# Rounding in two steps and float32 rope tables in an eight-core attention and feed-forward kernel

## The chip, the cores and the metric

The kernel runs on the 8 cores of one Trainium2 chip. Each core computes one of the 8 batch elements with the same program; the cores don't talk to one another. The metric is the device time in microseconds of the slowest core.

## The reference

For each batch element `x` (2048 tokens of 2048 numbers, float32) the reference computes a layer norm, a causal attention on it, a feed-forward block with quantized weights and activations, and combines them:

```
xn = layernorm(x)
s  = attention(xn)            # 32 heads of 128, 8 key/value heads, rope, causal
g  = silu(ffn(xn))
y  = x + s * g

rope:       q*cos + rotate_half(q)*sin          (k the same)
ffn(x):     h = gelu(silu(bitlinear(x, w1) + b1)); h = layernorm(h)*g + b
            bitlinear(h, w2) + b2               # inner width 8192
bitlinear:  act_quant(rms_norm(x)) @ weight_quant(w)
act_quant:  scale = 127 / max|x| per token; clip(round(x*scale), -128, 127) / scale
weight_quant: ternary, scale from mean|w|
```

The rounding in `act_quant` is what the change touches in two places; the rope tables are what it touches in the third.

## The kernel before, in words

The kernel is written for the five engines by hand. A small class keeps a list of instructions for each engine; `b.do` (line 79) appends work and gives it an event, `b.wait` (line 39) makes an engine wait for one, `b.dma` (line 65) starts a transfer on a queue, with four semaphores in turn for SyncE's queue and four for GpSimd's: a transfer also waits for the fourth one before it. `b.barrier` (line 90) makes all engines and queues meet. Every engine runs its list in the written order.

The program goes through phases with a barrier behind each:

- Start (lines 180 to 205): constants, the causal mask, the identity and the two rope tables `cosTb_sb`, `ssTb_sb` of 128 x 2048 bf16 are loaded.
- Phase A (lines 207 to 366), 16 tiles of 128 tokens: SyncE loads `xld`; VectorE and ScalarE compute the layer norm into `xn32`; ScalarE makes a bf16 copy `xnbf`; VectorE finds the largest value and quantizes into `xqbf` (function `quant`, lines 296 to 314). TensorE transposes `xnbf` (line 322) in four groups of four, each emptied by ScalarE (line 332) before the next starts, and then `xqbf` (line 343) in the same manner (line 353). GpSimd's queue stores the quantized tile in `xq_sc`.
- P1kv and P2q: keys, values and queries, with rope on VectorE. P3flash: attention, with the ternary form of w1 made beside it. F1: the first feed-forward product, its results `h_sc` stored in float32. P4out: the attention's output product.
- Phase F2 (lines 1026 to 1256), 16 tiles of 128 tokens by 8192: `emit_m1(qt)` loads a tile of `h_sc`, applies Gelu into `ab2` (line 1090), takes statistics (line 1097) and normalizes (line 1147); `emit_m2(qt)` scales (line 1163, VectorE), adds the bias (line 1165, GpSimd), finds the largest value (line 1170), takes the sum of squares (line 1174), quantizes (function `quant2w`, lines 1192 to 1209), transposes (line 1222, TensorE, emptied by ScalarE at line 1233) and stores in `xq2_sc`. There are two of `ab2` and `xqt2`. The program emits `emit_m1(qt+1)` ahead of `emit_m2(qt)`. The Gelu of tile qt+1 waits for its load, for the quantization of tile qt-1 (`h_free`) and for the store of tile qt-1 (`st2_free`).
- M2: the second product, and the combination with x and s.

Rounding to a whole number is done by adding and subtracting 12582912 (MAGIC, 1.5 times 2 to the 23rd) in float32.

Of the kernel before, what the change touches and what calls it, by code (L numbers as in the profile page):

```python
# [7 lines left out]
F32 = mybir.dt.float32  # L8
BF16 = mybir.dt.bfloat16
AF = mybir.ActivationFunctionType  # L10
ALU = mybir.AluOpType
AX = mybir.AxisListType

MAGIC = 12582912.0
SC_ATT = 0.08838834764831845
NEG_HALF = -0.5
EPS = 1e-5
T, D, DI = 2048, 2048, 8192
# [91 lines left out]
def build_nc(debug=False, upto=99):  # L110
    nc = bass.Bass("TRN2", target_bir_lowering=False)
    b = B()

    def inp(name, shape, dtype=F32):
        return nc.dram_tensor(name, shape, dtype, kind="ExternalInput").ap()
# [7 lines left out]
    g2_h = inp("lng", [1, DI])  # L123
    bb2_h = inp("lnb", [1, DI])
    b2_h = inp("b2", [1, D])
    cosb_h = inp("cosTb", [128, T], BF16)
    sinb_h = inp("sinTb", [128, T], BF16)
    tri_h = inp("trimask", [128, 1024], BF16)
    id_h = inp("ident", [128, 128])
    y_h = nc.dram_tensor("y", [T, D], F32, kind="ExternalOutput").ap()  # L130
# [27 lines left out]
    e = ctx.enter_context  # L158
# [19 lines left out]
    b2cols = e(nc.sbuf_tensor("b2cols", [128, ND], F32))  # L178
    srow = e(nc.sbuf_tensor("srow_w", [1, 96], F32))
    wacc = e(nc.sbuf_tensor("wacc", [128, 8], F32))  # L180

    b.dma("sync", tri2b[:], tri_h[:, :])
    ev_idf = b.dma("sync", identf[:], id_h[:, :])

    def init_consts(v):
# [3 lines left out]
        v.memset(ones_bf[:], 1.0)  # L189
        v.memset(cpool[:, 0:1], SC_ATT)  # L190
        v.memset(cpool[:, 2:3], -1.0)
        return v.memset(cpool[:, 1:2], NEG_HALF)
    ev_cst = b.do("vector", init_consts, mark="dv")
    b.wait("vector", ev_idf)
    ev_idb = b.do("vector", lambda v: v.tensor_copy(identb[:], identf[:]),
                  mark="dv")
# [4 lines left out]
    er = rope_ctx.enter_context  # L201
    cosTb = er(nc.sbuf_tensor("cosTb_sb", [128, T], BF16))
    ssTb = er(nc.sbuf_tensor("ssTb_sb", [128, T], BF16))
    b.dma("sync", cosTb[:], cosb_h[:, :])
    b.dma("sync", ssTb[:], sinb_h[:, :])

    b.phase = "A"
    if upto >= 1:
        pa = ExitStack()
        ea = pa.enter_context  # L210
        xld = [ea(nc.sbuf_tensor(f"xld{j}", [128, D], F32)) for j in range(2)]
        xn32 = ea(nc.sbuf_tensor("xn32", [128, D], F32))
        tq32 = ea(nc.sbuf_tensor("tq32", [128, D], F32))
        xnbf = ea(nc.sbuf_tensor("xnbf", [128, D], BF16))
        xqbf = ea(nc.sbuf_tensor("xqbf", [128, D], BF16))
        xqst = ea(nc.sbuf_tensor("xqst", [128, D], BF16))
        trashA = ea(nc.sbuf_tensor("trashA", [128, D], BF16))
        stc = ea(nc.sbuf_tensor("stc", [128, 20], F32))
        pA_ps = ExitStack()
# [8 lines left out]
        for i in range(NT):  # L228
# [11 lines left out]
                mark="ac")  # L240
# [27 lines left out]
            def xnf(v, bu=buf):  # L268
# [17 lines left out]
                         mark="ac")  # L286
# [9 lines left out]
            def quant(v, i=i):  # L296
                v.tensor_mul(m1c[:, i:i + 1], stc[:, RST:RST + 1],
                             stc[:, MX:MX + 1])
                v.drain()
                v.tensor_scalar_max(m1c[:, i:i + 1], m1c[:, i:i + 1], EPS)  # L300
                v.drain()
                v.reciprocal(stc[:, RM:RM + 1], m1c[:, i:i + 1])
                v.drain()
                v.tensor_mul(stc[:, QS:QS + 1], stc[:, RST:RST + 1],
                             stc[:, RM:RM + 1])
                v.drain()
                v.tensor_scalar_mul(stc[:, QS:QS + 1], stc[:, QS:QS + 1],
                                    127.0)
                v.drain()
                v.tensor_scalar_mul(tq32[:], xn32[:], stc[:, QS:QS + 1])  # L310
                v.drain()
                return v.tensor_scalar(xqbf[:], tq32[:], MAGIC, MAGIC,
                                       ALU.add, ALU.subtract)
            ev_q = b.do("vector", quant, mark="dv")

            b.waits("tensor", [ev_xc, ev_idb])
# [198 lines left out]
    if upto >= 3:  # L515
# [19 lines left out]
        for half in range(2):  # L535
# [14 lines left out]
            for oc in range(8):  # L550
                for tb in range(2):
# [18 lines left out]
                    if half == 0:  # L570
                        ev_cp = b.do("vector", lambda v, ps=ps:
                                     v.tensor_copy(vstg[:], ps[:]),
                                     mark="dv")
# [56 lines left out]
    if upto >= 4:  # L630
# [22 lines left out]
        for qr in range(4):  # L653
            cast_evs = []
            for dc in range(ND):
# [9 lines left out]
                    mark="ac")  # L665
# [297 lines left out]
    if upto >= 7:  # L963
# [26 lines left out]
        for qt in range(NT):  # L990
            ab = abuf[qt % 2]
# [34 lines left out]
    if upto >= 8:  # L1026
        pg = ExitStack()
        eg = pg.enter_context
# [15 lines left out]
        for ri, dstt in ((0, gbc), (1, bbc)):  # L1044
            for ob in range(NOB):
# [105 lines left out]
        def emit_m2(qt):  # L1151
            j = qt % 2
            B0 = 17 * j
            ab = ab2[j]
            xq = xqt2[j]

            def C(i):
                return stq[:, B0 + i:B0 + i + 1]
            ev_zn = fstate["zn"][qt]
            b.waits("vector", [ev_zn])  # L1160
            ev_gmv = b.do("vector", lambda v, ab=ab: (
                v.drain(),
                v.tensor_mul(ab[:], ab[:], gbc[:]))[-1], mark="dv")
            b.waits("gpsimd", [ev_gmv, fstate["pool_prev"]])
            ev_gmp = b.do("gpsimd", lambda g, ab=ab: g.tensor_add(  # L1165
                ab[:], ab[:], bbc[:]), mark="gp")
            fstate["pool_prev"] = ev_gmp
            ev_gm = ev_gmp
            b.waits("vector", [ev_gmp])
            ev_mx = b.do("vector", lambda v, C=C, ab=ab: v.reduce_max(  # L1170
                C(T2c), ab[:], AX.X, apply_absolute_value=True), mark="dv")
            b.waits("scalar", [ev_gm, fstate["sq2_prev"]])
            ev_sq2 = b.do("scalar", lambda s, C=C, ab=ab, xq=xq:
                          s.activation(xq[:], ab[:], AF.Square,
                                       accum_out=C(SQ2)), mark="ac")
            fstate["sq2_prev"] = ev_sq2
            b.wait("vector", ev_sq2)

            def preR(v, C=C):
                v.tensor_scalar_mul(C(EXRc), C(SQ2), 1.0 / DI)  # L1180
                v.drain()
                return v.tensor_scalar_add(C(EXRc), C(EXRc), EPS)
            ev_pr = b.do("vector", preR, mark="dv")
            b.wait("scalar", ev_pr)
            ev_r2 = b.do("scalar", lambda s, C=C: (
                s.activation(C(LNRc), C(EXRc), AF.Ln),
                s.drain(),
                s.activation(C(RST2), C(LNRc), AF.Exp,
                             scale=NEG_HALF))[-1], mark="ac")
            b.waits("vector", [ev_r2, ev_mx])  # L1190

            def quant2w(v, qt=qt, C=C, ab=ab, xq=xq):
                v.tensor_mul(C(M2c), C(RST2), C(T2c))
                v.drain()
                v.tensor_scalar_max(C(M2c), C(M2c), EPS)
                v.drain()
                v.tensor_scalar(c2c[:, qt:qt + 1], C(M2c), wsc[:, 5:6],
                                1.0 / 127.0, ALU.mult, ALU.mult)
                v.reciprocal(C(RM2c), C(M2c))
                v.drain()  # L1200
                v.tensor_mul(C(QS2c), C(RST2), C(RM2c))
                v.drain()
                v.tensor_scalar_mul(C(QS2c), C(QS2c), 127.0)
                v.drain()
                v.tensor_scalar(ab[:], ab[:], C(QS2c), MAGIC, ALU.mult,
                                ALU.add)
                v.drain()
                return v.tensor_single_scalar(xq[:], ab[:], MAGIC,
                                              ALU.subtract)
            ev_q2 = b.do("vector", quant2w, mark="dv")  # L1210
            h_free[j] = ev_q2
            b.waits("tensor", [ev_q2, st2_free[j]])
            last_ev = None
            evx_prev = [None, None]
            for grp in range(NT):
                pt = pT3[grp % 2]

                def trx(t, grp=grp, pt=pt, xq=xq):
                    ins = None
                    for jj in range(4):  # L1220
                        oc = grp * 4 + jj
                        ins = t.transpose(pt[:, jj * 128:(jj + 1) * 128],  # L1222
                                          xq[:, oc * 128:(oc + 1) * 128],
                                          identb[:])
                    return ins
                b.wait("tensor", evx_prev[grp % 2])
                ev_t = b.do("tensor", trx, mark="pe")
                b.wait("scalar", ev_t)

                def evx(sc, grp=grp, pt=pt, xq=xq):  # L1230
                    dst = xq[:].rearrange("p (oc t) -> p oc t", oc=NOC)[
                        :, grp * 4:(grp + 1) * 4, :]
                    return sc.copy(dst, pt[:].rearrange(
                        "p (j t) -> p j t", j=4))
                last_ev = b.do("scalar", evx, mark="ac")
                evx_prev[grp % 2] = last_ev
            b.wait("gpsimd", last_ev)
            st2_free[j] = b.dma(
                "gpsimd",
                xq2_sc[:, :, qt * 128:(qt + 1) * 128].rearrange(  # L1240
                    "oc o t -> o oc t"),
                xqt2[j][:].rearrange("p (oc t) -> p oc t", oc=NOC))
# [11 lines left out]
    if upto >= 9:  # L1254
# [46 lines left out]
        for quar in range(4):  # L1301
# [11 lines left out]
            for j in range(4):  # L1313
# [7 lines left out]
                            mark="dv")  # L1321
# [197 lines left out]
```

How the kernel before makes its waits and increments, by code:

```python
        def f(e, sem=sem, val=val):  # L49
            e.wait_ge(self.semh[sem], val)
# [23 lines left out]
        def f(e, dst=dst, src=src, sem=sem):  # L74
            e.dma_start(out=dst, in_=src).then_inc(self.semh[sem], 16)
# [9 lines left out]
        def f(e, fn=fn, mark=mark):  # L85
            fn(e).then_inc(self.semh[mark], 1)
# [9 lines left out]
            def f(e):  # L96
                try:
                    e.drain()
                except Exception:
                    pass
                e.nop().then_inc(self.semh["bar"], 1)
# [2 lines left out]
            def f(e, tgt=tgt):  # L104
                e.wait_ge(self.semh["bar"], tgt)
# [1315 lines left out]
    def fin(g):  # L1421
        for s_ in ("dg0", "dg1", "dg2", "dg3"):
            g.wait_ge(b.semh[s_], b.cnt.get(s_, 0))
```

## Time and profile before

| | us |
|---|---|
| timed runs, median (lowest, highest) of 2 | 7594.67 (7562.12, 7627.22) |
| the profiled execution | 7541.48 |
| its span, slowest core (core 2) | 7539.7 |
| spans of the 8 cores | 7464.9 to 7539.7 |
| busy: TensorE matmuls | 4186.8 |
| busy: VectorE | 2208.4 |
| busy: ScalarE | 1974.7 |
| busy: GpSimd | 868.3 |

The profile is of one execution, on the core that took longest. The span runs from the first to the last instruction; the execution's own time is 1.8 us longer. Busy time is summed over the whole span, so an engine with a small share may still be the one that everything waits for in one stage. In the chain of waits each piece is what released the next, from the last instruction backwards.

### The profile page before, as it was taken

The page shows a single profiled execution, that of the slowest core. Times are in us where ns is not written, and L with a number is a line of the kernel's source. Part 1 is how long each engine was busy: PE and PEld are TensorE (multiplying, and loading weights), DVE is VectorE, ACT ScalarE, POOL GpSimd, SP SyncE. Part 2 cuts the span into 40 slices and gives each one's busy share as a digit, 9 for nine tenths or more (in the row PEclk, how much of TensorE's full clock was granted, in tenths as well). Part 3 has the DMA queues.
Part 4 walks back from the last instruction along what each step waited for, and adds up shares of the span by engine and source line. Part 5 has one row for each costly group of instructions (what it writes and reads, how often), then busy time and mean ns, then how long its engine had stood idle before and what let it go on. Part 6 is the DMA issues. An engine that isn't in the chain of part 4 may idle for free.

```text
span 7539.7 us, 51396 instructions; the slowest of 8 cores (7464.9 to 7539.7 us)
## 1 busy us (share of the span) xinstructions
PE 4186.8 (56%) x18473; PEld 1842.1 (24%) x18816; DVE 2208.4 (29%) x2155; ACT 1974.7 (26%) x2035; POOL 868.3 (12%) x606
## 2 busy tenths in 40 slices
PE   1167567533458887886667199500000001977976
PEld 1123223211123333332333044100000001433432
DVE  4411112354440003443445000244444443011111
ACT  4403434323346661111111300033333332000000
POOL 0000000001110000111222000022222222000000
PEclk9998878767779998998888599655555555988998
DMA  2211332485760005664777611122222223777876
GB/s 83 70 39 39 92 93 66 140 284 157 231 213 25 23 17 170 216 218 158 216 225 232 229 59 59 51 65 66 66 66 66 66 66 82 148 185 183 195 188 164
DMA packets 380545, 944.38 MB, mean 125 GB/s; under 512 B 50052, under 2 KB 279556, under 8 KB 347524
## 3 DMA queue, kind: packets, MB, share of 16 engines
q1 hardware_dynamic: 315720, 706.16, 32.5%
q0 software_dynamic: 64576, 234.92, 10.3%
q8 instruction: 154, 2.52, 0.1%
q14 instruction: 95, 0.78, 0.0%
HBM read 706.13 MB, written 234.88 MB: 125 GB/s over the span
## 4 chain that ended last, share of the span: by engine, by line
PE 44%; DMA 23%; DVE 12%; ACT 8%; POOL 4%; issue 4%; SPq 2%; DVEq 2%; POOLq 1%; ACTq 0%
PE pM L1376 10%; PE pF L928 8%; PE pO L1005 6%; POOL ab L1165 4%; DMA w1b<-w1t_sc 3%; DMA qbuf<-q_sc 3%; PE pA L682 3%; DMA xq_sc<-xqt 3%; PE pB L682 3%; DMA wstg<-wkvq 3%; DMA h_sc<-hsil 2%; DVE bnsF L1097 2%; DMA y<-ocb 2%; PE pA L559 2%; DMA w1t_sc<-tern 2%
## 5 line engine op out<-in xcount | busy, mean ns | idle before, releaser
L928 PE MATMUL pF<-w1b,xq1b 128*128 128x512 bf16 x4014 | 934.5, 394 | 304.5 <-DMA w1b<-w1t_sc 221.8
L1376 PE MATMUL pM<-x2q,w2b 128*128 128x512 bf16 x4008 | 905.4, 384 | 95.3 <-DMA w2b<-w2t_sc 89.9
L1222 PE MATMUL pT<-identb,xqt 128*128 128x128 bf16 x1024 | 136.9, 300 | 1363.0 <-DVE stq L1087 1199.0
L798 ACT ACTIVATE Pp<-pS 128x1024 bf16<-128x1024 f32 x544 | 549.8, 1022 | 662.4 <-PE pS L781 583.0
L928 PEld LDWEIGHTS pF<-w1b,xq1b 128*128 128x128 bf16 x4096 | 409.7, 101 | 830.4 <-issue 385.5
L1376 PEld LDWEIGHTS pM<-x2q,w2b 128*128 128x128 bf16 x4096 | 402.5, 99 | 574.7 <-issue 115.9
L1005 PE MATMUL pO<-woutb,abuf 128*128 128x512 bf16 x2007 | 441.7, 380 | 164.5 <-DMA abuf<-at_sc 162.1
L946 ACT ACTIVATE hsil<-htmp 128x512 f32<-128x512 f32 x256 | 161.3, 630 | 1069.5 <-DVE htmp L939 1067.4
L1222 PEld LDWEIGHTS pT<-identb,xqt 128*128 128x128 bf16 x1024 | 90.0, 128 | 1411.3 <-issue 1396.5
L776 PE MATMUL pS<-qbuf,k_fm 128*128 128x512 bf16 x525 | 216.7, 413 | 320.0 <-DMA qbuf<-q_sc 320.0
L939 DVE SCALAR_TENSOR_TENSOR htmp<-pF,c1c,b1bc 128x512 f32<-128x512 f32 x256 | 190.7, 750 | 640.4 <-PE pF L928 478.5
L682 PE MATMUL pA<-xn_fm,wres 128*128 128x512 bf16 x1004 | 233.5, 389 | 195.4 <-ACT wres L663 194.3
L808 PE MATMUL pAV<-Pp,v_km 128*128 128x512 bf16 x516 | 210.8, 409 | 223.5 <-DVE atile L845 191.0
L845 DVE TENSOR_TENSOR atile<-pAV,zr 128x1024 bf16<-128x1024 f32 x64 | 78.3, 1224 | 850.3 <-ACT zr L842 843.3
L1097 DVE BATCH_NORM_STATS2 bnsF<-ab 128x6 f32<-128x512 f32 x256 | 153.5, 678 | 542.2 <-ACT ab L1090 542.2
L1342 ACT ACTIVATE gb<-mtmp,b2cols 128x512 bf16<-128x512 f32 x64 | 46.2, 722 | 1004.4 <-DVE mtmp L1338 1004.4
L1005 PEld LDWEIGHTS pO<-woutb,abuf 128*128 128x128 bf16 x2048 | 200.7, 98 | 405.4 <-issue 165.1
L394 DVE TENSOR_REDUCE wacc<-wch 128x1 f32<-128x2048 f32 (+1 forms) x80 | 285.3, 3566 | 32.9 <-DMA wch<-w1T 25.8
L487 DVE SCALAR_TENSOR_TENSOR tern<-wch,wsc,tern 128x2048 bf16<-128x2048 f32 (+1 forms) x80 | 290.6, 3632 | 6.7 <-issue 0.9
L1165 POOL TENSOR_TENSOR ab<-ab,bbc 128x8192 f32<-128x8192 f32 x16 | 278.9, 17433 | 0.0
L75 POOL DMA_DIRECT2D h_sc<-hsil x256 | 152.7, 597 | 888.8 <-ACT hsil L946 850.6
L781 PE MATMUL pS<-qbuf,k_fm 128*128 128x512 bf16 x544 | 223.8, 411 | 26.6 <-DMA qbuf<-q_sc 25.7
(180 smaller groups left out, 5083.9 us busy)
## 6 DMA issues: line engine op xcount, KB each, us to landing
wch<-w1T SPq DMA_DIRECT2D x32, 4096.0 KB
wch<-w2T SPq DMA_DIRECT2D x128, 1024.0 KB
h_sc<-hsil POOLq DMA_DIRECT2D x256, 256.0 KB, 4.2
hbF<-h_sc SPq DMA_DIRECT2D x16, 4096.0 KB
wstg<-wkvq SPq DMA_DIRECT2D x96, 512.0 KB
w1t_sc<-tern POOLq DMA_DIRECT2D x16, 2048.0 KB, 25.5
w1b<-w1t_sc SPq DMA_DIRECT2D x16, 2048.0 KB
w2t_sc<-tern POOLq DMA_DIRECT2D x64, 512.0 KB, 9.1
```

The costliest lines, as they stand in the source:

```text
L394: v.tensor_reduce(wacc[:, 2 + wi:3 + wi], buf[:, 0:F], AX.X, ALU.add, apply_absolute_value=True)
L487: return v.scalar_tensor_tensor(tb[:, 0:F], buf[:, 0:F], wsc[:, 3 * wi:3 * wi + 1], tb[:, 0:F], ALU.is_gt, ALU.subtract)
L682: ins = t.matmul(ps[:, nb * 512:(nb + 1) * 512], wres2[:, dc * 1024 + oc * 128: dc * 1024 + (oc + 1) * 128], xn_fm[:, dc * T + tb * 1024 + ...
L776: t.matmul(pS[par][:, 0:512], k_fm[:, kvh0 * T + kt * 128: kvh0 * T + (kt + 1) * 128], qb[:, kvh0 * 512:(kvh0 + 1) * 512], start=True, sto ...
L781: ins = t.matmul(pS[par][:, 512:1024], k_fm[:, kvh1 * T + kt * 128: kvh1 * T + (kt + 1) * 128], qb[:, kvh1 * 512:(kvh1 + 1) * 512], start= ...
L798: s.activation(Pp[pp][:], pS[par][:], AF.Exp, scale=SC_ATT), mark="ac")
L928: ins = t.matmul(ps[:], xq1b[:, dc * T + qt * 128: dc * T + (qt + 1) * 128], wb_[:, dc * 512:(dc + 1) * 512], start=(dc == 0), stop=(dc == ...
L1005: ins = t.matmul(pO[par4][:, dpb * 512:(dpb + 1) * 512], ab[:, (h // 4) * 512 + (h % 4) * 128: (h // 4) * 512 + (h % 4 + 1) * 128], woutb[ ...
L1097: ins = v.bn_stats(bnsF[j][:, c_ * 6:(c_ + 1) * 6], ab[:, c_ * 512:(c_ + 1) * 512])
L1165: ev_gmp = b.do("gpsimd", lambda g, ab=ab: g.tensor_add(ab[:], ab[:], bbc[:]), mark="gp")
L1222: ins = t.transpose(pt[:, jj * 128:(jj + 1) * 128], xq[:, oc * 128:(oc + 1) * 128], identb[:])
L1376: ins = t.matmul(ps[:], wb2_[:, oc * 128:(oc + 1) * 128], x2q[:, oc * 512:(oc + 1) * 512], start=(oc == 0), stop=(oc == NOC - 1))
```

## The change

In three places.

Start: the rope tables come as float32 (1 MB each) into a scratch tile `tbl32`, VectorE converts them to the bf16 tables, and a barrier of all engines follows, after which the scratch is given up. VectorE also fills a small tile `fcol` with a 0 and a 1, worked out at run time.

Phase A: in place of one instruction that adds and subtracts MAGIC there are four: add and subtract M64 (1.5 times 2 to the 52nd) into a new tile `qqA`, multiply by `fcol[:, 1]`, add and subtract MAGIC, and add the two parts. In float32 the first part is 0 and the factor 1, so the values are the same as before.

F2: in place of two instructions over 8192 elements there are four chunks of 2048, each with five instructions of the same kind (scale, M64 pair, multiply by `fcol`, MAGIC pair, sum), with a drain behind each, and a new scratch tile `qFq`. Only behind the last of the 20 comes the event that TensorE and the next load wait for.

```diff
+    def init_fcol(v):
+        v.memset(fcol[:, 0:1], 0.5)
+        v.drain()
+        v.tensor_scalar(fcol[:, 0:1], fcol[:, 0:1], MAGIC, MAGIC, ALU.add,
+                        ALU.subtract)
+        v.drain()
+        v.tensor_scalar_mul(fcol[:, 0:1], fcol[:, 0:1], 2.0)
+        v.drain()
+        return v.tensor_scalar(fcol[:, 1:2], fcol[:, 0:1], -1.0, 1.0,
+                               ALU.mult, ALU.add)
+    b.do("vector", init_fcol, mark="dv")
...
-    b.dma("sync", cosTb[:], cosb_h[:, :])
-    b.dma("sync", ssTb[:], sinb_h[:, :])
+    tbl_ctx = ExitStack()
+    tbl32 = tbl_ctx.enter_context(
+        nc.sbuf_tensor("tbl32", [128, 2 * T], F32))
+    ev_t1 = b.dma("sync", tbl32[:, 0:T], cos_h[:, :])
+    ev_t2 = b.dma("sync", tbl32[:, T:2 * T], sin_h[:, :])
+    b.waits("vector", [ev_t1, ev_t2])
+    ev_tc = b.do("vector", lambda v: (
+        v.tensor_copy(cosTb[:], tbl32[:, 0:T]),
+        v.drain(),
+        v.tensor_copy(ssTb[:], tbl32[:, T:2 * T]))[-1], mark="dv")
+    b.barrier()
+    tbl_ctx.close()
...
                 v.tensor_scalar_mul(tq32[:], xn32[:], stc[:, QS:QS + 1])
                 v.drain()
-                return v.tensor_scalar(xqbf[:], tq32[:], MAGIC, MAGIC,
-                                       ALU.add, ALU.subtract)
+                v.tensor_scalar(qqA[:], tq32[:], M64, M64, ALU.add,
+                                ALU.subtract)
+                v.drain()
+                v.tensor_scalar_mul(tq32[:], tq32[:], fcol[:, 1:2])
+                v.drain()
+                v.tensor_scalar(tq32[:], tq32[:], MAGIC, MAGIC, ALU.add,
+                                ALU.subtract)
+                v.drain()
+                return v.tensor_tensor(xqbf[:], tq32[:], qqA[:], ALU.add)
...
-                v.tensor_scalar(ab[:], ab[:], C(QS2c), MAGIC, ALU.mult,
-                                ALU.add)
-                v.drain()
-                return v.tensor_single_scalar(xq[:], ab[:], MAGIC,
-                                              ALU.subtract)
+                v.drain()
+                for cq in range(4):
+                    sq = slice(cq * 2048, (cq + 1) * 2048)
+                    v.tensor_scalar_mul(ab[:, sq], ab[:, sq], C(QS2c))
+                    v.drain()
+                    v.tensor_scalar(qFq[:], ab[:, sq], M64, M64, ALU.add,
+                                    ALU.subtract)
+                    v.drain()
+                    v.tensor_scalar_mul(ab[:, sq], ab[:, sq], fcol[:, 1:2])
+                    v.drain()
+                    v.tensor_scalar(ab[:, sq], ab[:, sq], MAGIC, MAGIC,
+                                    ALU.add, ALU.subtract)
+                    v.drain()
+                    last = v.tensor_tensor(xq[:, sq], ab[:, sq], qFq[:],
+                                           ALU.add)
+                    v.drain()
+                return last
```

VectorE in F2, the end of one tile's quantization before; `xqt` is the quantized tile, the memsets belong to the next tile's statistics:

```order
L1201 TENSOR_TENSOR stq<-stq 128x1
L1203 TENSOR_SCALAR stq<-stq 128x1
L1205 TENSOR_SCALAR ab<-ab,stq 128x8192
L1208 TENSOR_SCALAR xqt<-ab 128x8192
L1086 MEMSET stq 128x1
L1087 MEMSET stq 128x1
L1097 BN_STATS bnsF<-ab 128x6 x16
```

The same place after, with the first of the four chunks and the beginning of the second; behind the fourth stand the two memsets and the `BN_STATS` as before:

```order
L1234 TENSOR_TENSOR stq<-stq 128x1
L1236 TENSOR_SCALAR stq<-stq 128x1
L1241 TENSOR_SCALAR ab<-ab,stq 128x2048
L1243 TENSOR_SCALAR qFq<-ab 128x2048
L1246 TENSOR_SCALAR ab<-ab,fcol 128x2048
L1248 TENSOR_SCALAR ab<-ab 128x2048
L1251 TENSOR_TENSOR xqt<-ab,qFq 128x2048
L1241 TENSOR_SCALAR ab<-ab,stq 128x2048
```

Nothing that was there has changed its place; two instructions of 8192 elements have become four times five of 2048.

VectorE in phase A before, from the last small scale instruction (line 307) to the next tile's first:

```order
L307 TENSOR_SCALAR stc<-stc 128x1
L310 TENSOR_SCALAR tq<-xn,stc 128x2048
L312 TENSOR_SCALAR xqbf<-tq 128x2048
L235 TENSOR_REDUCE stc<-xld 128x1
L236 MEMSET stc 128x1
```

And after:

```order
L332 TENSOR_SCALAR stc<-stc 128x1
L335 TENSOR_SCALAR tq<-xn,stc 128x2048
L337 TENSOR_SCALAR qqA<-tq 128x2048
L340 TENSOR_SCALAR tq<-tq,fcol 128x2048
L342 TENSOR_SCALAR tq<-tq 128x2048
L345 TENSOR_TENSOR xqbf<-tq,qqA 128x2048
L260 TENSOR_REDUCE stc<-xld 128x1
L261 MEMSET stc 128x1
```

Three instructions more stand between the quantization's start and the next tile's reduction.

SyncE's queue at the start before; the `NO_OP` belongs to a barrier:

```order
L75 DMA tri2b<-trimask 128x1024
L75 DMA identf<-ident 128x128
L75 DMA cosTb_sb<-cosTb 128x2048
L75 DMA ssTb_sb<-sinTb 128x2048
L75 DMA xld<-x 128x2048 x16
L101 NO_OP
```

And after:

```order
L76 DMA tri2b<-trimask 128x1024
L76 DMA identf<-ident 128x128
L76 DMA tbl<-cosT 128x2048
L76 DMA tbl<-sinT 128x2048
L102 NO_OP
L76 DMA xld<-x 128x2048 x16
L102 NO_OP
```

The x tiles stand behind a barrier now, and the two tables ahead of it have twice the bytes.

## Rows read from the trace of the kernel before

**Rows 1.** The page: busy time of VectorE, and the chain that ended last, by engine.
```profile
PE 4186.8 (56%) x18473; PEld 1842.1 (24%) x18816; DVE 2208.4 (29%) x2155; ACT 1974.7 (26%) x2035; POOL 868.3 (12%) x606
...
PE 44%; DMA 23%; DVE 12%; ACT 8%; POOL 4%; issue 4%; SPq 2%; DVEq 2%; POOLq 1%; ACTq 0%
```

**Rows 2.** Timeline of one tile of F2: start us, us, engine, line, what [idle before].
```profile
5360.83 2.83 POOL L75 DMA_DIRECT2D xq_sc<-xqt  x1 [32.50 <-ACT xqt L1233]
...
5377.05 7.03 ACT L1090 ACTIVATE ab<-hbF 128x8192 f32<-128x8192 f32 x1
...
5384.27 9.59 DVE L1097 BATCH_NORM_STATS2 bnsF<-ab 128x6 f32<-128x512 f32 x16 [35.89 <-ACT ab L1090]
...
5405.38 17.43 POOL L1165 TENSOR_TENSOR ab<-ab,bbc 128x8192 f32<-128x8192 f32 x1
...
5422.92 8.69 DVE L1170 TENSOR_REDUCE stq<-ab 128x1 f32<-128x8192 f32 x1 [18.02 <-POOL ab L1165]
...
5433.86 4.49 DVE L1205 TENSOR_SCALAR ab<-ab,stq 128x8192 f32<-128x8192 f32 x1
...
5455.31 2.82 POOL L75 DMA_DIRECT2D xq_sc<-xqt  x1 [32.50 <-ACT xqt L1233]
```

**Rows 3.** Chain that ended last, same stretch: start us, us, what.
```profile
5360.83 14.86 DMA xq_sc<-xqt
...
5438.42 4.43 DVE xqt L1208
...
5442.89 0.21 issue
5443.10 0.60 PE pT L1222 x4
```

**Rows 4.** Groups of VectorE by line and form: busy us, mean ns | idle before.
```profile
L1205 DVE TENSOR_SCALAR ab<-ab,stq 128x8192 f32<-128x8192 f32 x16 | 71.8, 4486 | 1.2
L1208 DVE TENSOR_SCALAR xqt<-ab 128x8192 bf16<-128x8192 f32 x16 | 70.8, 4427 | 1.2
L709 DVE TENSOR_TENSOR qstg<-a16q,b16q 128x1024 bf16<-128x1024 bf16 x64 | 44.3, 693 | 5.1 <-issue 0.4
...
L1405 DVE TENSOR_TENSOR ocb<-xcb,sg 128x2048 f32<-128x2048 f32 x16 | 36.7, 2293 | 1.6 <-issue 0.4
L1402 DVE TENSOR_TENSOR sg<-scb,gq 128x2048 f32<-128x2048 bf16 x16 | 36.7, 2292 | 32.5 <-DMA y<-ocb 31.3
...
L310 DVE TENSOR_SCALAR tq<-xn,stc 128x2048 f32<-128x2048 f32 x16 | 20.6, 1286 | 1.2
L312 DVE TENSOR_SCALAR xqbf<-tq 128x2048 bf16<-128x2048 f32 x16 | 19.6, 1227 | 1.2
```

**Rows 5.** Timeline of the second tile of phase A.
```profile
51.95 1.23 DVE L312 TENSOR_SCALAR xqbf<-tq 128x2048 bf16<-128x2048 f32 x1
...
53.98 0.59 ACT L332 COPY xn_fm<-pTA 128x512 bf16<-128x512 bf16 x1 [0.82 <-PE pTA L322]
...
54.96 0.58 PE L343 MATMUL pTA<-identb,xqbf 128*128 128x128 bf16 x4 [1.06 <-ACT xn_fm L332]
...
60.63 1.91 ACT L238 ACTIVATE trashA<-xld 128x2048 bf16<-128x2048 f32 x1
```

**Rows 6.** Chain at the start, and from phase A into the next phase.
```profile
4.60 9.18 DMA xld<-x
...
358.93 4.79 DMA xq_sc<-xqst
...
364.31 0.33 SPq L75
...
364.69 6.03 DMA wstg<-wkvq
```

**Rows 7.** Busy us (instructions) by engine in phase A and F2; PEclk, DMA share, GB/s.
```profile
14.00:355.00 341.00, 73.72 (x504) 43.73 (x504) 163.20 (x304) 147.10 (x239) 17.49 (x15) 1.00 0.23 68
4860.00:6375.00 1515.00, 136.92 (x1024) 89.95 (x1024) 617.11 (x622) 535.61 (x432) 430.26 (x64) 0.50 0.22 67
```

More of the change, by code:

```diff
@@ L14 @@
 MAGIC = 12582912.0
+M64 = 6755399441055744.0
 SC_ATT = 0.08838834764831845
@@ L125, in build_nc @@
     b2_h = inp("b2", [1, D])
-    cosb_h = inp("cosTb", [128, T], BF16)
-    sinb_h = inp("sinTb", [128, T], BF16)
+    cos_h = inp("cosT", [128, T])
+    sin_h = inp("sinT", [128, T])
     tri_h = inp("trimask", [128, 1024], BF16)
@@ L180, in build_nc @@
     wacc = e(nc.sbuf_tensor("wacc", [128, 8], F32))
+    fcol = e(nc.sbuf_tensor("fcol", [128, 2], F32))
     b.dma("sync", tri2b[:], tri_h[:, :])
@@ L216, in build_nc @@
         xqst = ea(nc.sbuf_tensor("xqst", [128, D], BF16))
+        qqA = ea(nc.sbuf_tensor("qqA", [128, D], F32))
         trashA = ea(nc.sbuf_tensor("trashA", [128, D], BF16))
@@ L1061, in build_nc @@
         bnt = eg(nc.sbuf_tensor("bnt", [128, 64], F32))
+        qFq = eg(nc.sbuf_tensor("qFq", [128, 2048], F32))
         ab2 = [eg(nc.sbuf_tensor(f"ab2{j}", [128, DI], F32))
@@ L1495 @@
     cosT, sinT = _rope_tables()
-    cosTb = cosT.astype(ml_dtypes.bfloat16)
-    sinTb = sinT.astype(ml_dtypes.bfloat16)
     base = np.where(np.arange(128)[:, None] > np.arange(128)[None, :],
@@ L1510 @@
             wkvq=wkvq, woutT=woutT, w1T=w1T, w2T=w2T, b1=b1, lng=lng,
-            lnb=lnb, b2=b2, cosTb=cosTb, sinTb=sinTb, trimask=trimask,
+            lnb=lnb, b2=b2, cosT=cosT, sinT=sinT, trimask=trimask,
             ident=ident))
```

## The prediction

> **What bounds the kernel now.** I read the page first: VectorE is busy for only 29% of the span, and the chain that ended last changes engine all the time, with 12% of it on DVE [rows 1]. What an added VectorE instruction costs depends on the stage it is in. The change puts VectorE work into three stages: the start, phase A (16 token tiles, the first stretch of rows 7) and phase F2 (16 token tiles, the second). For each I opened the timeline of one tile, then the chain.
>
> F2 is a ring with nothing beside it [rows 2]. One store of a finished tile begins on POOL at 5360.83 us and the next at 5455.31: 94.5 us a tile. In between the reader sees a single hand passing on: the store lands, only then ScalarE starts the Gelu of the tile after next (5377.05; it writes the buffers of the tile that was just stored), VectorE takes its statistics (5384.27), GpSimd adds the bias (5405.38, 17.43 us), VectorE takes the maximum (5422.92), then the two quantizing instructions (5433.86 and 5438.42), and TensorE starts the transposes at 5443.10, after which the next store goes. The chain of the same stretch says it from the other side: the store's 14.86 us stand in it whole, and from the end of the second quantizing instruction to the first transpose there is only the handing over, 0.21 us of it "issue" [rows 3]. DVE is idle more than half of this tile, but all its idle time lies before or after the quantization: the transposes wait for the last quantizing instruction, and the Gelu and its load for what comes after it.
>
> Phase A is different [rows 5]. In the second tile the quantized values are ready at 51.95 + 1.23 = 53.18 us, but ScalarE still empties the last group of the other transposes until 53.98 + 0.59 = 54.57, and the transposes of the quantized tile begin at 54.96; the other tiles have the same pattern. So the quantization has cover there.
>
> **The change part by part, F2.** Before, one tile is quantized by two instructions over 8192 elements, 4.486 and 4.427 us [rows 4], with a gap of 0.075 between them (1.2 us over 16): 8.99 us. After, there are four chunks of 2048 elements with five instructions each. Their prices at this size are in the same rows: float32 times a per-partition scalar 1.286 (L310), add and subtract of a constant 1.227 (L312, which writes bf16; the 8192 pair L1205 and L1208 shows that float32 output isn't dearer by more than the 0.06 which the scalar operand costs), float32 plus float32 2.293 (L1405). A chunk is 2 x 1.286 + 2 x 1.227 + 2.293 = 7.32 us; four are 29.28. Between 20 instructions lie 19 drains at 0.075, 1.43 us. Together 30.71 us, which is 21.72 more than before. Nothing lies beside it on the ring, so it comes 16 times: 347.5 us. The next tile's load is released by the same event as the transposes are, and so shifts with them. The bounds of the sum instruction: at its lowest the bf16 row L709 scaled, 0.693 us for 1024 elements, some 1.3 for 2048 (an estimate); at its highest 2.293. I take 2.293, because both inputs are float32 as in L1405. The in-place writes and the start at an offset in the row are not shown for this size; L1205 writes in place at full rate, so I charge nothing.
>
> These durations can be set against a rule. The Trainium skill, "VectorE: DVE Perf Modes", section "The TRN2 errata", prices an SBUF-to-SBUF instruction at 58 cycles plus the elements over the mode's factor, at 0.96 GHz. By it the 2048 instructions would be 1.13 and 2.19 us and the 8192 pair 4.33 each, so F2 would grow by an estimated 16 x 19.5 = 312 us. The rows show 1.227 to 1.286 and 2.293, so here the trace disagrees with that formula and the sum doesn't use it.
>
> **Phase A.** Before: 1.286 + 0.075 + 1.227 = 2.59 us. After: the same five instructions once, 7.32 us, and four gaps, 0.30: 7.62. That is 5.03 more. The cover: TensorE starts at 54.96; had it waited for VectorE alone it would have started about 0.25 us (the handing over seen in F2, 5442.85 to 5443.10) after 53.18. So 1.53 us are free. What is late next is the quantization itself; it then sets the start of the transposes, of the ScalarE copies behind them and of the next tile's Square, which is behind them on ScalarE. The next reduction (L235, 2.29 us) moves too, behind the quantization on VectorE, but the transposes and copies it runs beside take 5.7 us (54.96 to the next Square at 60.63), so it stays hidden. 5.03 - 1.53 = 3.5 us a tile, 56 us for 16. The bounds: 40 (sum instruction at half price) and 80 (no cover).
>
> **The start.** Before, the tables come as bf16 and nothing waits for them; the first x tile is asked for at 4.60 and there 9.18 us later, 13.78 [rows 6]. After, 2 MB of float32 come first, VectorE converts them, all engines meet at a barrier which also waits for these loads, and only then is x asked for. The tables in float32 are as many bytes as the bf16 tables and the x tile together, so they land by about 13.8 at the latest and I take 12.5, as they are issued without the wait that holds x until 4.60. Two conversions at 1.227 (bound: 2.29, one element at a time as in L1405) are 2.5 us, handing over 0.2, the barrier 0.6 (the one after phase A: store landed at 358.93 + 4.79 = 363.72, next load issued at 364.31). The load of 1 MB by itself isn't shown; the nearest rows are half a MB in 6.03 and 1 MB beside the tables in 9.18. I take 6.5. x lands at 22.3, 8.5 later. Ends: 3 and 15. The four instructions that fill fcol run while the tables are on their way; nothing waits.
>
> **The sum** is 347.5 + 56 + 8.5 = 412. Against the profiled execution of 7541.5 us this gives 7954. The two timed runs of before have a median of 7594.7, 53 us above the profiled one; what I add doesn't depend on that, so I forecast 7594.7 + 412 = 8007 us (rounded). All other stages have the same instructions.
>
> **Rivals.** First, the sum instruction runs at twice the rate since its output is bf16. For it: L709 with bf16 everywhere does. Against: L1402 with two bf16 inputs and float32 out takes 2.292 [rows 4], so the narrow type of one side isn't enough. It would take 1.07 us from each of 80 instructions, 85 us: 7921. Second, the four single-input instructions lose their fast rate (in-place pieces at offsets, or the scratch tile's place in memory): each 1.03 dearer, 4 x 80 x 1.03 = 330 us: 8337. Against it: all long single-input rows of the trace are at the fast rate, in place or not. Third, on the other side: the ring of F2 isn't closed, so that the idle VectorE time takes the longer quantization in. It would be so if the next Gelu could begin before the store has landed, and it would need 21.7 us of cover a tile. What speaks for it is the double buffer and 71% idle VectorE; against it, the Gelu starts within 1.4 us of the store's landing (5360.83 + 14.86 = 5375.69, then 5377.05). Then only phase A and the start remain: 7594.7 + 64.5 = 7659, not slower by what can be told.
>
> A word on TensorE: its granted clock is 0.50, the 1.2 GHz level, all through F2, and 1.00, 2.4 GHz, in phase A [rows 7], yet four transposes are about 0.6 us in both (5443.10 and 54.96) [rows 3, 5], so a lower clock in a longer phase A would cost nothing there.
>
> **How the numbers follow.** Forecast 0.87, first rival 0.06, second 0.05, third 0.02. The forecast's own spread: the start's -5 to +7, gaps that might be double (16 x 1.4 = 22), the two runs of before 32 to either side, and the 53 between profile and median. That gives 7940 to 8070. To 8 in 10, taking in the first rival at the low end, I give 7915 to 8080. A measurement of this kernel tells about 2%, 152 us, from no change: slower by more 0.97, within 0.02, faster by more 0.01 (nothing speaks for it).
>
> **What would show it.** In the changed profile: about 116.2 us from store to store in F2; 64 sum instructions at 2.29 us and 256 single-input ones at 1.23 to 1.29 there; VectorE busy 2208 + 16 x 20.4 + 16 x 4.8 + 2.5, some 2614 us; 3.5 us more a tile in phase A, with the transposes of the quantized tile waiting for VectorE; x landed near 22 us. A ring still at 94.5 us, or single-input pieces at 2.29, would make me wrong.

## The result and the profile after

The changed kernel takes 8062.8 us (median of 13 runs, 7935 to 8190) where the kernel before took 7632.4 us on the same occasions (median of 10). Some executions of either kernel are disturbed, with a lower clock on one die; the ratio without them is 1.056, with a 95% interval of 1.050 to 1.062. The forecast was 8007 us, a ratio of 8007 / 7594.7 = 1.054, slower. The measured ratio lies within 0.2% of it, and the median time 0.7% above 8007, inside the stated range. The interval is 0.6% to either side, so a part of that closeness is luck; the stages below are the stricter test.

The page of the changed kernel, with its span, the busy times, and the chain that ended last by engine, beside [rows 1]:

```profile
span 8018.6 us, 52127 instructions; the slowest of 8 cores (7916.8 to 8018.6 us)
...
PE 4275.3 (53%) x18473; PEld 1864.6 (23%) x18816; DVE 2615.2 (33%) x2497; ACT 1973.0 (25%) x2035; POOL 863.2 (11%) x606
...
PE 42%; DMA 21%; DVE 17%; ACT 8%; issue 4%; POOL 4%; DVEq 2%; SPq 1%; POOLq 1%; ACTq 0%
```

VectorE has gone from 2208.4 to 2615.2 us busy; the working of the prediction gave 2614. GpSimd and ScalarE are within 1%. DVE's share of the chain that ended last has gone from 12 to 17%: from some 905 us (12% of 7539.7) to some 1363 (17% of 8018.6). The shares are rounded to whole per cents, so the difference of 458 is good to about 80 us; the 407 us of added busy time fit into it whole.

One tile of F2, the timeline that answers to [rows 2]:

```profile
5597.69 2.83 POOL L76 DMA_DIRECT2D xq_sc<-xqt  x1 [54.55 <-ACT xqt L1278]
...
5613.90 7.03 ACT L1123 ACTIVATE ab<-hbF 128x8192 f32<-128x8192 f32 x1
...
5642.22 17.43 POOL L1198 TENSOR_TENSOR ab<-ab,bbc 128x8192 f32<-128x8192 f32 x1
...
5659.76 8.69 DVE L1203 TENSOR_REDUCE stq<-ab 128x1 f32<-128x8192 f32 x1 [18.03 <-POOL ab L1198]
...
5670.75 1.29 DVE L1241 TENSOR_SCALAR ab<-ab,stq 128x2048 f32<-128x2048 f32 x1
...
5699.18 2.29 DVE L1251 TENSOR_TENSOR xqt<-ab,qFq 128x2048 bf16<-128x2048 f32 x1
...
5701.72 1.01 PE L1267 MATMUL pT<-identb,xqt 128*128 128x128 bf16 x8 [105.33 <-DVE stq L1120]
...
5713.93 2.82 POOL L76 DMA_DIRECT2D xq_sc<-xqt  x1 [54.28 <-ACT xqt L1278]
```

From store to store it is 116.24 us, where it was 94.5. Everything up to the maximum (5659.76) stands as far behind the store as before, 62.07 against 62.09 us; then the quantization runs from 5670.75 to 5701.47, 30.7 us in place of 9.0, and the transposes begin 0.25 us behind it.

The VectorE groups of the new instructions (busy us, mean ns, idle before), beside [rows 4]:

```profile
L1251 DVE TENSOR_TENSOR xqt<-ab,qFq 128x2048 bf16<-128x2048 f32 x64 | 146.7, 2292 | 4.8
...
L1241 DVE TENSOR_SCALAR ab<-ab,stq 128x2048 f32<-128x2048 f32 x64 | 82.3, 1286 | 5.7
L1246 DVE TENSOR_SCALAR ab<-ab,fcol 128x2048 f32<-128x2048 f32 x64 | 82.3, 1286 | 5.0
L1243 DVE TENSOR_SCALAR qFq<-ab 128x2048 f32<-128x2048 f32 x64 | 78.5, 1227 | 4.9
L1248 DVE TENSOR_SCALAR ab<-ab 128x2048 f32<-128x2048 f32 x64 | 78.5, 1227 | 4.9
...
L345 DVE TENSOR_TENSOR xqbf<-tq,qqA 128x2048 bf16<-128x2048 f32 x16 | 36.7, 2291 | 1.2
```

The five instructions of F2 cost 1.286, 1.227, 1.286, 1.227 and 2.292 us: each is the price taken from a row of before at the same size, also when it writes in place and at an offset. The sum writes bf16 at the full 2.29, so its narrow output brings nothing.

Phase A, the second tile, beside [rows 5]:

```profile
66.63 0.58 ACT L364 COPY xn_fm<-pTA 128x512 bf16<-128x512 bf16 x1 [0.82 <-PE pTA L354]
...
68.57 2.29 DVE L345 TENSOR_TENSOR xqbf<-tq,qqA 128x2048 bf16<-128x2048 f32 x1
...
71.11 0.58 PE L375 MATMUL pTA<-identb,xqbf 128*128 128x128 bf16 x4 [4.57 <-DVE xqbf L345]
...
76.49 1.91 ACT L263 ACTIVATE trashA<-xld 128x2048 bf16<-128x2048 f32 x1
```

The last copy of the other transposes (66.63) ends at 67.21, and TensorE now waits for VectorE until 71.11. From there to the next Square it is 5.4 us, and the reduction which comes before that is hidden.

The start, beside [rows 6]:

```profile
13.57 1.23 DVE L225 CAST cosTb_sb<-tbl 128x2048 bf16<-128x2048 f32 x1 [9.11 <-DMA tbl<-sinT]
...
16.28 0.80 SPq L76 DMA_DIRECT2D xld<-x  x2
23.14 2.29 DVE L260 TENSOR_REDUCE stc<-xld 128x1 f32<-128x2048 f32 x1 [7.03 <-DMA xld<-x]
```

The conversions begin at 13.57, when the tables have landed; the first x tile is asked for at 16.28 and used at 23.14, where it was used at 13.92.

A ledger of core 2 in the two profiled executions, each stage between the first or last start of one instruction in it:

| stretch | before | after | difference | forecast |
|---|---|---|---|---|
| start to the first reduction of phase A | 13.9 | 23.1 | +9.2 | +8.5 |
| first to last reduction of phase A (15 tiles) | 315.5 | 369.7 | +54.2 | +52.5 |
| last reduction of A to the first Gelu group of F2 | 4542.9 | 4607.8 | +64.9 | +3.5 |
| F2, to the first matmul of M2 | 1540.7 | 1889.8 | +349.1 | +347.5 |
| M2 | 1126.7 | 1128.2 | +1.5 | 0 |

The third row holds the only difference that was not forecast, and no instruction of it was changed. It has the last tile of phase A (+3.6), and 94 us come from one product: on core 2 of this execution the attention's output product (the matmuls that write `pO`) ran at a lower granted clock. The windows of that stage, core 2 after, core 0 after (same program, same execution) and core 2 before (the columns are length, busy us of PE, PEld, DVE, ACT, POOL, then PEclk, DMA share, GB/s):

```profile
4340.00:4885.00 545.00, 535.70 (x2007) 223.03 (x2048) 36.66 (x16) 0.01 (x1) 8.56 (x16) 0.81 0.14 44
```
```profile
4368.00:4818.00 450.00, 444.95 (x2048) 200.97 (x2048) 36.66 (x16) 0.46 (x1) 8.42 (x16) 0.99 0.16 53
```
```profile
4308.00:4756.00 448.00, 441.71 (x2007) 200.74 (x2048) 36.66 (x16) 0.00 (x0) 8.57 (x16) 1.00 0.16 52
```

The same 2048 matmuls of core 0 took 445 us at a clock of 0.99; core 2's took 536 us at 0.81. TensorE was busy for 98 to 99% of the stretch in both. By their median matmul there, cores 2 and 3 of this execution have 437 ns and the other six 379. The rest of the stretch adds up to -33 us.

The other cores and runs tell whether the change does this. Over the eight cores, phase A's 15 tiles differ by 54.1 to 54.2 us between the two executions, F2 by 346 to 349 and the start by 6.5 to 10.8 (8.7 on average); the third row differs by anything from -12 to +113 (46 on average). Four of the experiments below (`no_f2`, `ring_open`, `chunk_events`, `after_open3`) have the changed start and phase A and the same instructions in this stretch: the mean of their cores there is 4522, 4507, 4502 and 4490 us, against 4506 before and 4552 in the changed kernel. (`f2_only` has 4546 and `one_more_ts` 4720, and both have cores whose output product took 485 to 552 us in place of 457.) So the third row is a scatter between executions and cores, and not an effect of the change. What sets the clock of a core in one execution isn't shown.

### The profile page after: what moved, and what is told of

Its sections match the earlier page's. It is cut to its first block, busy times and chain, and to the rows that moved or that the text cites. A ratio compares the mean times of both kernels' runs of the same rounds, so it can differ in the third digit from the quotient of the medians.

```text
span 8018.6 us, 52127 instructions; the slowest of 8 cores (7916.8 to 8018.6 us)
## 1 busy us (share of the span) xinstructions
PE 4275.3 (53%) x18473; PEld 1864.6 (23%) x18816; DVE 2615.2 (33%) x2497; ACT 1973.0 (25%) x2035; POOL 863.2 (11%) x606
## 4 chain that ended last, share of the span: by engine, by line
PE 42%; DMA 21%; DVE 17%; ACT 8%; issue 4%; POOL 4%; DVEq 2%; SPq 1%; POOLq 1%; ACTq 0%
PE pM L1421 9%; PE pF L960 7%; PE pO L1037 7%; POOL ab L1198 3%; DMA w1b<-w1t_sc 3%; PE pA L714 3%; DMA xq_sc<-xqt 3%; PE pB L714 3%; DMA wstg<-wkvq 2%; DMA qbuf<-q_sc 2%; DMA h_sc<-hsil 2%; DVE xqt L1251 2%; DVE bnsF L1130 2%; DMA y<-ocb 2%; DMA w1t_sc<-tern 2%
## 5 line engine op out<-in xcount | busy, mean ns | idle before, releaser
L1037 PE MATMUL pO<-woutb,abuf 128*128 128x512 bf16 x2007 | 535.7, 437 | 171.4 <-DMA abuf<-at_sc 167.6
L808 PE MATMUL pS<-qbuf,k_fm 128*128 128x512 bf16 x525 | 216.5, 412 | 295.7 <-DMA qbuf<-q_sc 295.7
L1037 PEld LDWEIGHTS pO<-woutb,abuf 128*128 128x128 bf16 x2048 | 223.0, 109 | 484.0 <-issue 484.0
L1278 ACT COPY xqt<-pT 128x512 bf16<-128x512 bf16 x256 | 137.5, 586 | 567.4 <-PE pT L1267 567.2
L1049 DVE CAST sst<-pO 128x2048 bf16<-128x2048 f32 x16 | 36.7, 2291 | 642.7 <-PE pO L1037 642.7
```

Of the source, the lines that this page charges most:

```text
L808: t.matmul(pS[par][:, 0:512], k_fm[:, kvh0 * T + kt * 128: kvh0 * T + (kt + 1) * 128], qb[:, kvh0 * 512:(kvh0 + 1) * 512], start=True, sto ...
L1037: ins = t.matmul(pO[par4][:, dpb * 512:(dpb + 1) * 512], ab[:, (h // 4) * 512 + (h % 4) * 128: (h // 4) * 512 + (h % 4 + 1) * 128], woutb[ ...
```

## The experiments

**One part alone: F2.** The changed kernel with the tables and phase A's quantization as before, so that only F2's quantization (and fcol) is left of the change:

```diff
-    ev_t1 = b.dma("sync", tbl32[:, 0:T], cos_h[:, :])
-    ev_t2 = b.dma("sync", tbl32[:, T:2 * T], sin_h[:, :])
-    ...
+    b.dma("sync", cosTb[:], cosb_h[:, :])
+    b.dma("sync", ssTb[:], sinb_h[:, :])
...
-                v.tensor_scalar(qqA[:], tq32[:], M64, M64, ALU.add,
-                                ALU.subtract)
-                ...
+                return v.tensor_scalar(xqbf[:], tq32[:], MAGIC, MAGIC,
+                                       ALU.add, ALU.subtract)
```

> The kernel before with the change of F2 alone (four chunks of five instructions, and fcol). The ring theory: all 21.7 us of added VectorE work a tile come through, store to store about 116.3 us instead of 94.5, +348 us in all, a ratio to before of 1.046. The rival, that a part of the 5.6% comes from how the three edits act together (a shifted phase, a changed clock), expects well under 1.04 here. If idle VectorE time took it in: 1.00.

The ratio was 1.046, 95% interval 1.026 to 1.065. Two stores in its F2, by the timeline of GpSimd:

```profile
5526.31 2.83 POOL L76 DMA_DIRECT2D xq_sc<-xqt  x1 [54.28 <-ACT xqt L1260]
...
5642.83 2.82 POOL L76 DMA_DIRECT2D xq_sc<-xqt  x1 [54.28 <-ACT xqt L1260]
```

116.5 us between these two, and 116.1 to 116.8 between all of the first 15 stores (the last follows after 74.7 us, where it was 53.3 before: there is no further Gelu). The interval of the ratio is too wide to tell 4.6% from well under 4; the stages do it. The first 15 tiles of phase A take 314.8 us, as before (315.5), the first x tile is used at 13.7 us on average of the cores, as before (13.8), and F2 takes 1888 us where it took 1540. The F2 part accounts for 4.6 of the 5.6%, as added up.

**The other parts alone.** The changed kernel with F2's quantization as before:

```diff
-                for cq in range(4):
-                    ...
+                v.tensor_scalar(ab[:], ab[:], C(QS2c), MAGIC, ALU.mult,
+                                ALU.add)
+                v.drain()
+                return v.tensor_single_scalar(xq[:], ab[:], MAGIC,
+                                              ALU.subtract)
```

> The changed kernel with F2's quantization as before, so phase A and the float32 tables alone. The sum expects +8.5 at the start (x landed near 22 to 23 us instead of 13.8) and +3.5 us a tile in phase A, +65 us, a ratio of 1.009; store to store in F2 back at 94.5 us. The rival of an interaction expects 1.02 or more here. If phase A's cover were 5 us instead of 1.5: 1.001.

The ratio was 1.007, 1.0005 to 1.014. The stores of F2 are 94.4 us apart again:

```profile
5405.98 2.83 POOL L76 DMA_DIRECT2D xq_sc<-xqt  x1 [33.13 <-ACT xqt L1265]
...
5500.42 2.83 POOL L76 DMA_DIRECT2D xq_sc<-xqt  x1 [32.50 <-ACT xqt L1265]
```

The two halves give 1.046 and 1.007 and together 1.056 was measured: they add, within their intervals. By stages they add to within a microsecond: phase A's 369.7 us stand in `no_f2` as in the changed kernel, and F2's 1888 in `f2_only`. No interaction is needed.

**Opening the ring at the store.** The changed kernel; Gelu doesn't wait for the store of the tile before last, the Square, which is the first to write that buffer, does:

```diff
-            b.waits("scalar", [ev_h, ev_ms, h_free[j], st2_free[j],
-                   fstate["sq2_prev"]])
+            b.waits("scalar", [ev_h, ev_ms, h_free[j],
+                   fstate["sq2_prev"]])
...
-            b.waits("scalar", [ev_gm, fstate["sq2_prev"]])
+            b.waits("scalar", [ev_gm, fstate["sq2_prev"], st2_free[j]])
```

> The changed kernel, but the Gelu of F2 no longer waits for the store of the tile before last; the Square, which is the first to write that buffer, waits for it. Values are the same. If the store closes the ring, the Gelu can start when its load has landed, some 12.5 us after the quantization instead of 27.4, so about 14.9 us a tile less, 15 tiles, -220 us against the changed kernel, a ratio to before of 1.027, store to store about 101.5. The rival, that something else (ScalarE's order, the load, the transfers' contention) would close it at nearly the same place, expects 1.045 to 1.056.

The ratio was 1.029, 1.015 to 1.043. The stores, and the chain from one tile's last sum to the next Gelu:

```profile
5482.67 2.83 POOL L76 DMA_DIRECT2D xq_sc<-xqt  x1 [54.29 <-ACT xqt L1278]
...
5584.27 2.82 POOL L76 DMA_DIRECT2D xq_sc<-xqt  x1 [54.29 <-ACT xqt L1278]
```

```profile
5672.08 2.30 DVE xqt L1251
...
5674.55 12.21 DMA hbF<-h_sc
...
5686.88 1.28 ACT L1123
```

101.6 us between these stores, 102.2 on average over four tiles in a row. The piece to look for in the chain is the one that has taken the store's place: where [rows 3] has the store's 14.86 us, this one has the load of `h` with 12.21 us, issued when the last sum is done. So the store did close the ring, and once it is gone the load does. The rival, by which something else held it at nearly the same place, falls: it expected 1.045 or more.

**The same work, released in pieces.** The changed kernel with the same 20 instructions, and an event behind each chunk:

```diff
-            ev_q2 = b.do("vector", quant2w, mark="dv")
+            b.do("vector", quant2w, mark="dv")
+            q_evs = []
+            for cq in range(4):
+                ...
+                q_evs.append(b.do("vector", qchunk, mark="dv"))
+            ev_q2 = q_evs[-1]
...
-                b.wait("tensor", evx_prev[grp % 2])
+                b.waits("tensor", [evx_prev[grp % 2], q_evs[grp // 4]])
```

> The changed kernel with the same 20 instructions, but an event behind each chunk of 2048, so that TensorE and ScalarE can take the four groups of a chunk while VectorE works at the next. If only the single event at the end makes all of the work count, 3 of 4 chunks' transposes (11.3 us for 16 groups) go under the quantization: -8.4 us a tile, -135 us, a ratio to before of 1.038, VectorE busy unchanged. The rival, that the instructions slow one another down when they run side by side (SBUF or handing over), expects less than half of that gain.

The ratio was 1.047, 1.029 to 1.064, where 1.038 was expected: too wide an interval to tell by itself, but the timeline does. From the last sum to the next Gelu's table load, and the store in the chain of the tile ahead:

```profile
5595.04 2.29 DVE L1253 TENSOR_TENSOR xqt<-ab,qFq 128x2048 bf16<-128x2048 f32 x1
...
5597.51 0.32 SPq L76 DMA_DIRECT2D hbF<-h_sc  x1
...
5601.25 2.82 POOL L76 DMA_DIRECT2D xq_sc<-xqt  x1 [46.11 <-ACT xqt L1279]
5619.52 1.28 ACT L1123 ACT_TABLE_LOAD   x1 [18.88 <-DMA xq_sc<-xqt]
```

```profile
5489.54 18.47 DMA xq_sc<-xqt
```

The pieces worked as meant: from the end of the last sum (5597.33) to the store (5601.25) it is 3.9 us, where it was 5713.93 - 5701.47 = 12.5 in the changed kernel, so 8.5 us are gone. VectorE's instructions kept their durations. But only 4.9 us arrive: 111.5 a tile on average of the 14 intervals of the ring, instead of 116.4. The store now starts 3.7 us behind the load of `h`, 4 MB that took 12.2 us in `ring_open`, and the store takes 18.2 and 18.5 us in these two tiles (18.2 to 19.4 in the ring) instead of 14.8. That is 3.4 or more of the missing 3.6. Neither side had this: the instructions didn't slow one another, the store beside the load took longer. In `after_open3` and `before_open3` below, where the load goes out 8.0 us behind the store, the store takes 25.5 and 25.4 us (median).

**One instruction more.** The changed kernel, with the multiply by fcol done twice in each chunk of F2:

```diff
                     v.tensor_scalar_mul(ab[:, sq], ab[:, sq], fcol[:, 1:2])
                     v.drain()
+                    v.tensor_scalar_mul(ab[:, sq], ab[:, sq], fcol[:, 1:2])
+                    v.drain()
```

> The changed kernel with one more multiply by fcol in each chunk of F2 (the factor is 1, values stay). If each VectorE instruction there counts in full, store to store grows by 4 x (1.286 + 0.075) = 5.4 us, from 116.2 to 121.6, and VectorE busy by 82 us. If the ring had any slack left, it would stay at 116.2.

```profile
5424.24 2.83 POOL L76 DMA_DIRECT2D xq_sc<-xqt  x1 [59.88 <-ACT xqt L1280]
...
5545.87 2.83 POOL L76 DMA_DIRECT2D xq_sc<-xqt  x1 [59.67 <-ACT xqt L1280]
```

121.6 us from store to store, 5.4 more than 116.2: 4 times (1.286 + 0.075) is 5.44. On average of the 14 intervals it is 121.8 against 116.4. VectorE was busy for 2697.9 us, 82.7 more. (The whole execution took 8281 us, with TensorE's granted clock lower in other stages; only F2 is read here.)

**All three waits off the ring, with the change.** Store awaited by the Square, an event for each chunk, and:

```diff
-            b.waits("sync", [h_free[j], fstate["hb_free"]])
+            b.waits("sync", [ev_gb_done if qt < 2 else None,
+                             fstate["hb_free"]])
```

> The changed kernel with three waits of F2 taken off the ring: the store awaited by the Square, an event for each chunk, and the load of h waiting only for the Gelu that frees its one buffer. All of the change's VectorE work stays. Theory: between quantization and Gelu only the last chunk's transposes remain, about 3 us instead of 27.4, so a tile takes some 92 us, 2.5 less than before's 94.5; with +65 from phase A and the start the ratio to before is 1.003. The rival, that two transfers side by side or ScalarE's order put a new wait there, expects over 100 us a tile and 1.02 or more.

```profile
5411.30 2.83 POOL L76 DMA_DIRECT2D xq_sc<-xqt  x1 [45.77 <-ACT xqt L1280]
...
5503.91 2.82 POOL L76 DMA_DIRECT2D xq_sc<-xqt  x1 [46.14 <-ACT xqt L1280]
```

92.6 us here, 92.3 on average of five. The fastest run took 7595.1 us and the fastest of before beside it 7545.8, a ratio of 1.007, of one run against one and so without an interval; the distance of the stores is what counts here. F2 takes 1539 us, where before's took 1540: the change's F2 work costs less than the waits that stood there.

**The same without the change.** The kernel before with the three edits, and its quantization in four chunks of two instructions:

> The kernel before with the same three edits of waits, its quantization cut into four chunks of two instructions. Chunks cost 1.6 us a tile more on VectorE, 24 us of waiting go: about 72 us a tile instead of 94.5, -360 us, a ratio of 0.952. The rival as in the last: over 80 us a tile, 0.97 or more.

```profile
5416.54 2.83 POOL L75 DMA_DIRECT2D xq_sc<-xqt  x1 [26.33 <-ACT xqt L1240]
...
5489.70 2.82 POOL L75 DMA_DIRECT2D xq_sc<-xqt  x1 [26.33 <-ACT xqt L1240]
```

```profile
5264.35 1.23 DVE L1214 TENSOR_SCALAR xqt<-ab 128x2048 bf16<-128x2048 f32 x1
...
5269.98 1.28 ACT L1091 ACT_TABLE_LOAD   x1
5270.58 2.83 POOL L75 DMA_DIRECT2D xq_sc<-xqt  x1 [26.72 <-ACT xqt L1240]
5271.28 7.03 ACT L1091 ACTIVATE ab<-hbF 128x8192 f32<-128x8192 f32 x1
...
5278.53 0.32 SPq L75 DMA_DIRECT2D hbF<-h_sc  x1
```

73.2 us between these, 73.0 on average of the 14 intervals. The fastest run took 7224.9 us against 7545.8: 0.957, again without an interval. In the timeline the Gelu's table load stands 4.4 us behind the end of the last quantizing instruction (5265.58), and 0.6 us ahead of the store, which no longer matters; the next load of `h` goes out at 5278.53, as soon as the Gelu has read the buffer. The chain now leaves VectorE at the end of the first chunk (5256.29 + 1.23 = 5257.52) and runs through the transposes and ScalarE's copies to the Gelu, so the last three chunks of VectorE have cover that they didn't have before.

**And GpSimd's part given to VectorE.** Bias addition and the two small instructions:

```diff
-            b.waits("gpsimd", [ev_gmv, fstate["pool_prev"]])
-            ev_gmp = b.do("gpsimd", lambda g, ab=ab: g.tensor_add(
-                ab[:], ab[:], bbc[:]), mark="gp")
+                v.drain(),
+                v.tensor_add(ab[:], ab[:], bbc[:]))[-1], mark="dv")
...
-            ev_nm = b.do("gpsimd", nmf, mark="gp")
+            ev_nm = b.do("vector", nmf, mark="dv")
```

> The last kernel, and GpSimd's two small instructions and its bias addition (17.4 us) done by VectorE instead (8.7 us). The maximum then comes about 6.9 us a tile earlier: some 65 us a tile, -110 us more, a ratio to before of 0.938. The rival, that VectorE itself becomes the bound (about 50 us busy a tile) or ScalarE's order holds it, expects no change against the last one, 0.95.

```profile
5425.75 2.75 POOL L75 DMA_DIRECT2D xq_sc<-xqt  x1 [63.23 <-ACT xqt L1237]
5492.55 2.76 POOL L75 DMA_DIRECT2D xq_sc<-xqt  x1 [64.05 <-ACT xqt L1237]
```

66.8 us here, 66.2 on average of the 14 intervals, 6.8 less than the last kernel's 73.0. The ratio to before was 0.943, 95% interval 0.922 to 0.964, so this version beats both kernels. The interval takes in the rival's 0.95; the tile time does not, as the rival expected no change there, and so it falls.

## Why the prediction was right

The mechanism was right, and not only the number.

F2. The step said that nothing lies beside the quantization on the ring and that 21.72 us come through 16 times. Measured: 116.2 against 94.5 us a tile, +349.1 for the stage against 347.5. Shown by three runs: alone it gives 1.046; one more instruction adds its duration and its gap in full (5.4 us a tile); and the waits the prediction named as the ring's (store, then Gelu; one event at the end) shorten the tile when they are taken out. That the load of `h` would close the ring next was not in the prediction; it was in the expectation of that experiment, and it came so.

The prediction reads the ring as one hand passing on, and leaves out why it is closed at all. Two tiles are in it. The statistics belong to the next tile, the product with `gbc` and all that follows it to the tile before, and that tile was normalized a turn ago; the product waits only because it is written behind the statistics in VectorE's list. The first turn of the kernel before shows it (`ab` of the normalization and of the product is one buffer, that of the statistics the other):

```profile
4895.41 7.21 ACT L1147 ACTIVATE ab<-ab,stq 128x8192 f32<-128x8192 f32 x1 [0.88 <-POOL stq L1140]
...
4911.16 9.59 DVE L1097 BATCH_NORM_STATS2 bnsF<-ab 128x6 f32<-128x512 f32 x16 [18.46 <-ACT ab L1090]
...
4923.44 8.69 DVE L1163 TENSOR_TENSOR ab<-ab,gbc 128x8192 f32<-128x8192 f32 x1
```

The product's input was ready at 4902.62; VectorE was idle until 4911.16, took the other tile's statistics, and started the product at 4923.44. So the added work counts in full because of the waits and of this order together. Writing the product, the addition and the maximum of a tile ahead of the next tile's statistics is an obvious remedy that no run here tried; what it would give stays open.

The prices. All five were within 0.002 us of the rows they were taken from. The first rival had the sum at half price on account of its bf16 output: the new groups have 2.292 and 2.291. (Its 7921 us takes 1.07 us off each instruction; with the 1.3 us of the prediction's own bound it is 0.99, and 7928.) The second had the single-input ones at the slow rate: 1.227 and 1.286. The formula of the Trainium skill, "VectorE: DVE Perf Modes", section "The TRN2 errata", which that section itself calls too low for a 2048-element copy, would have had an estimated 1.13 and 2.19 us and 312 us for F2: the trace after disagrees with it as the one before did.

Phase A. The step gave 3.5 us a tile, 5.03 of work less 1.53 of cover. Measured 54.2 over 15 tiles, 3.61. The cover was there, and the reduction behind stayed hidden.

The start. 8.5 us were forecast, 9.2 measured on core 2 and 8.7 on average of the cores. Its terms were off and partly made up for one another, which is luck: the tables were there at 13.5 us instead of 12.5, the conversions and the barrier took 2.8 (13.5 to 16.28) instead of 3.3, and x was there 6.7 us later instead of 6.5.

The third rival, that idle VectorE time takes it in, had "71% idle" for it. The idle time was real but lay in the wrong place; the run with all three waits off the ring shows that it could be used: 92.3 us a tile with all of the added work, less than before's 94.5.

What was not in the prediction is the scatter between executions, which in the profiled pair is +61 us between phase A and F2, and 1.5 in M2. The sum by stages (9.2 + 57.8 + 349.1 = 416 us, against 412) is the better test of the steps than the difference of the two spans, 479. The ratio of 1.056 agrees: of 7594.7 us it is 425, with an interval of 376 to 474.

## What to carry to other kernels

An engine that is busy for 29% of the span can still pay for every added instruction: ask of each stage whether its tile is a closed ring, by following what releases the first instruction of the next tile, and then an added duration counts once per turn. The same reading shows the remedy: a wait placed on the first instruction that touches a tile group, though only a later one needs it (here the Gelu for a buffer that the Square writes), together with one event for all chunks and a load that waits for too much, cost 24 us a tile, more than the change's 21.7 us of arithmetic. When a wait is taken away, look for the transfer that will now run beside another one. And ask of a ring which of its links are data and which are only the order in which the program was written.

## What was not expected of the hardware

A store beside a load took longer: the 2 MB store took 14.8 us alone, 18.2 to 19.4 us when it began 3.7 us behind the 4 MB load (12.2 us in `ring_open`), and 25.4 to 25.5 (median) when the load began 8.0 us behind it. What the load lost in these turns isn't shown.

A small GpSimd instruction stood for as long as a VectorE instruction with two SBUF inputs ran beside it. In the timeline of the kernel before, the first tile and the second:

```profile
4894.68 0.19 POOL L1138 TENSOR_TENSOR stq<-stq 128x1 f32<-128x1 f32 x1 [138.94 <-ACT stq L1133]
...
4923.44 8.69 DVE L1163 TENSOR_TENSOR ab<-ab,gbc 128x8192 f32<-128x8192 f32 x1
...
4925.35 6.83 POOL L1138 TENSOR_TENSOR stq<-stq 128x1 f32<-128x1 f32 x1 [30.07 <-ACT stq L1133]
```

The same 128 x 1 product took 0.19 us while VectorE was idle and 6.83 us beside VectorE's 8.69 us product, ending with it (4932.18 and 4932.13). It is so in 15 of the 16 tiles. It cost the ring next to nothing, though: the addition on GpSimd also needs VectorE's product, and starts 0.39 us behind its end here (4932.52). So the 6.8 us a tile from giving these two and the addition to VectorE come from the addition (17.43 us on GpSimd, 8.69 on VectorE), less some 2.3 us by which VectorE's product now starts later, behind the two small ones that wait for ScalarE. That is read from the timelines; the addition alone was not moved.

The granted clock of one core can differ from its neighbours' for a whole stage of one execution: 0.81 on core 2 against 0.99 on core 0 in the same product, 536 against 445 us.
